# GpSimd makes the layer norms' reciprocal root as a power with one Newton step, in place of ScalarE's root and VectorE's reciprocal

**Trace summary.** How to read it: one execution, slowest core, us unless ns; L and a number is a source line. 1 busy time by engine, 2 the same in 40 slices (tenths; PEclk the granted TensorE clock), 3 DMA queues, 4 the chain that set the end, 5 groups by cost and what they waited for, 6 DMA issues and landing times.

```text
span 490.4 us, 8758 instructions
## 1 busy us (share of the span) xinstructions
PE 394.3 (80%) x2696; PEld 268.9 (55%) x2696; DVE 351.4 (72%) x521; ACT 293.4 (60%) x476; POOL 196.2 (40%) x346
## 2 busy tenths in 40 slices
PE   1679999697999947258778888888888676999995
PEld 1557778686878847123434444444444375755553
DVE  4787674547773377599989999999999647554443
ACT  3534431641323326188979989889989944287770
POOL 0755641303530011574434344333334360068882
PEclk9989999987999997655555555555555568899998
DMA  8811000000000019569999999999999910075522
GB/s 291 335 43 43 2 1 1 0 1 0 1 1 1 1 31 214 89 117 172 192 167 188 192 183 193 191 183 195 184 184 189 183 32 2 5 255 175 171 88 86
DMA packets 146552, 56.18 MB, mean 115 GB/s; under 512 B 134992, under 2 KB 143056, under 8 KB 145888
## 3 DMA queue, kind: packets, MB, share of 16 engines
q1 hardware_dynamic: 146528, 55.87, 52.0%
HBM read 21.19 MB, written 1.11 MB: 45 GB/s over the span
## 4 chain that ended last, share of the span: by engine, by line
PE 45%; DVE 20%; DMA 15%; issue 11%; ACT 5%; POOL 2%; SPq 1%; DVEq 0%; POOLq 0%; ACTq 0%
DMA pT<-pu 13%; PE psum L1125 7%; DVE smax L1009 7%; PE psum L1126 6%; PE psum L1127 6%; PE psum L1174 5%; PE psum L1391 4%; PE psum L1414 3%; PE psum L1288 3%; PE psum L1392 3%; PE psum L1145 3%; ACT pu L724 3%; DVE pl L794 2%; PE psum L1304 2%; DMA toki<-in_tok 2%
## 5 line engine op out<-in xcount | busy, mean ns | idle before, releaser
L724 ACT ACTIVATE pu<-psum,smax,qsh 128x1024 uint16<-128x1024 f32 x128 | 153.4, 1202 | 22.2 <-POOL smax L357 13.8
L1009 DVE TENSOR_REDUCE smax<-psum 128x1 f32<-128x1024 f32 x128 | 153.7, 1219 | 12.2 <-POOL qsh L524 5.6
L1304 PE MATMUL psum<-kT,qT 64*128 64x512 bf16 x256 | 77.6, 605 | 27.4 <-ACT pu L724 22.2
L1288 PEld LDWEIGHTS psum<-vint,pT 128*128 128x128 f16 x1024 | 46.8, 106 | 70.8 <-issue 46.9
L357 POOL TENSOR_SCALAR smax<-smax,nqsh 128x1 f32<-128x1 f32 x120 | 32.1, 267 | 100.5 <-DVE smax L1009 100.4
L1288 PE MATMUL psum<-vint,pT 128*128 (+1 forms) x1024 | 61.0, 179 | 13.7 <-DMA pT<-pu 13.5
L595 POOL TENSOR_TENSOR hp<-hp,wb 128x512 f32<-128x512 f32 x32 | 40.4, 1286 | 40.2 <-DMA wb<-router_rows 33.2
L837 DVE TENSOR_TENSOR prod<-gate_s,psum 128x512 f32<-128x512 f32 x34 | 23.3, 685 | 42.7 <-POOL gate_s L472 16.1
L1101 DVE TENSOR_TENSOR hp<-sq,psum 128x512 f32<-128x512 f32 x32 | 20.8, 686 | 25.9 <-ACT sq L784 25.0
L1304 PEld LDWEIGHTS psum<-kT,qT 64*128 64x128 bf16 x256 | 13.5, 101 | 42.3 <-ACT pu L724 31.4
L644 ACT ACTIVATE gate_s<-psum 128x512 f32<-128x512 f32 x34 | 20.2, 595 | 25.6 <-PE psum L1127 25.6
(11 more groups left out here) (206 smaller groups left out, 864.5 us busy)
## 6 DMA issues: line engine op xcount, KB each, us to landing
wb<-router_rows SPq DMA_DIRECT2D x16, 512.0 KB, 3.8
cps<-in_cpw SPq DMA_DIRECT2D x3, 1024.0 KB, 12.5
X<-in_x SPq DMA_DIRECT2D x2, 512.0 KB, 4.1
craw<-in_ctx_t SPq DMA_DIRECT2D x1, 1024.0 KB, 7.8
tab<-in_table SPq DMA_DIRECT2D x1, 1024.0 KB, 10.5
side<-in_upper SPq DMA_DIRECT2D x1, 1024.0 KB, 14.5
e1raw<-in_rwg_t SPq DMA_DIRECT2D x2, 512.0 KB, 8.8
e1raw<-in_rw_t SPq DMA_DIRECT2D x2, 512.0 KB, 9.5
```

What stands on the lines that cost most here:

```text
L724: act.activation(part(pu, n, t), scores[slot(n, t)], ACT.Exp, bias=smax[t % 4][:, 1:2], scale=qsh[n % 3][:, t:t + 1], accum_out=zsum[n % 3 ...
L1009: dve.reduce_max(smax[t % 4][:, 0:1], scores[slot(n, t)], AX.X).then_inc(S["reduced"], 1)
L1288: mm = pe.matmul(mixed[:, t * HD:(t + 1) * HD], p[:, c * P:(c + 1) * P], vint[:, c, bass.ds(h * HD, HD)], start=c == 0, stop=c == NT - 1)
L1304: mm = pe.matmul(scores[slot(n, t)][:, b * HALF:(b + 1) * HALF], qT[n % 3][rows, t * P:(t + 1) * P], kT[n % 3][rows, :], start=True, stop= ...
```

**Timings so far.**

- median of 3 runs: 491.35 us (491.1 to 493.02)
- the profiled execution: 492.21 us, span 490.4 us
- mean granted TensorE clock: 0.763
- busy share: TensorE 80%, VectorE 72%, ScalarE 60%, GpSimd 40%

**Task.**

```python
def _layernorm(x, axis=-1, eps=1e-05):
    m = jnp.mean(x, axis=axis, keepdims=True)
    v = jnp.var(x, axis=axis, keepdims=True)
    return (x - m) / jnp.sqrt(v + eps)
...
    x = x + _L0_xattn_ref(_layernorm(x, axis=-1), itok_BxS_13_99985, ctx_2048, ctx_2048, ctx_2048)
    x = x + _L0_ffn_ref(_layernorm(x, axis=-1), L0_ffn_gate_cp, L0_ffn_up_cp, L0_ffn_down_cp)
    x = x + _L1_xattn_ref(_layernorm(x, axis=-1), ctx_2048, L1_xattn_Wq, L1_xattn_bq, L1_xattn_Wkv, L1_xattn_bkv, L1_xattn_Wp, L1_xattn_bp)
    x = x + _L1_ffn_ref(_layernorm(x, axis=-1), L1_ffn_sw1, L1_ffn_swg, L1_ffn_sw2, L1_ffn_rw1, L1_ffn_rwg, L1_ffn_rw2, L1_ffn_Wg, L1_ffn_Wdown, L1_ffn_Wup, L1_ffn_biases)
```

**Change tried.** GpSimd gets a function `root`: it adds eps to the variance, raises that to the power -0.5, and refines the result with one Newton step, six instructions in a chain on tiles of 128x8, each waiting for the one before it. ScalarE's `root` and VectorE's reciprocal are gone. On GpSimd, `root(0)` stands behind the cast of the identity (which waits for the identity's load) and ahead of cl; `root(1)` ahead of the key bias, which now also waits for the shift of norm 1; `root(2)` ahead of the cleared tiles; `root(3)` behind the low halves of the experts' weights.

```diff
--- before.py
+++ after.py
@@ -182,6 +182,8 @@
         std = place("", "std", [P, NT], FP32)
         shift = place("", "shift", [P, NT], FP32)
         rstd = place("", "rstd", [P, NT], FP32)
+        newton = place("", "newton", [P, NT], FP32)
+        nhalf = place("", "nhalf", [P, NT], FP32)
         eps = place("", "eps", [P, 1], FP32)
         kparts = place("", "kparts", [P, NT, 3, D + HD], BF16)
         vint = place("", "vint", [P, NT, D], FP16)
@@ -303,7 +305,7 @@
         S = {n: sem(n) for n in (
             "x_in0", "x_in1", "ident_in", "identb", "ctx_in", "tok_in", "cp_in0", "cp_in1", "cp_in2", "u_in", "tab_in", "side_in", "wkv_in", "wq_in", "moe_in",
             "e1_in", "wrow_out", "wb_in0", "wb_in1", "wb_in2", "wb_in3", "out_done",
-            "zeroed", "filled", "drained", "vec_own", "act_own", "summed", "residual",
+            "zeroed", "filled", "drained", "vec_own", "act_own", "pool_own", "summed", "residual",
             "variance", "std_ready", "scales_ready", "norm_ready", "norm_rest", "norm_high", "ctx_high", "ctx_low", "mask_ready",
             "activated", "masked", "high_ready", "low_ready",
             "control", "control_high", "control_low", "selected", "piece_high",
@@ -442,7 +444,20 @@
 
         @block.gpsimd
         def _(pool):
+            mine = Chain(pool, S["pool_own"])
             pool.memset(eps[:, :], EPS).then_inc(S["zeroed"], 1)
+            mine.mark(pool.memset(nhalf[:, :], -0.5))
+
+            def root(layer):
+
+                pool.wait_ge(S["variance"], 2 * layer + 2)
+                mine.link(pool.tensor_scalar(std[:, :], mv[:, :, 1], EPS, None, ALU.add))
+                mine.link(pool.tensor_tensor(rstd[:, :], std[:, :], nhalf[:, :], ALU.pow))
+                mine.link(pool.tensor_tensor(newton[:, :], rstd[:, :], rstd[:, :], ALU.mult))
+                mine.link(pool.tensor_tensor(newton[:, :], newton[:, :], std[:, :], ALU.mult))
+                mine.link(pool.tensor_scalar(newton[:, :], newton[:, :], -0.5, 1.5, ALU.mult, ALU.add))
+                pool.tensor_tensor(rstd[:, :], rstd[:, :], newton[:, :], ALU.mult).then_inc(S["std_ready"], 1)
+
             pool.wait_ge(S["ident_in"], 16)
             pool.tensor_copy(idb[:, :], idf[:, :]).then_inc(S["identb"], 1)
 
@@ -459,6 +474,7 @@
                 pool.tensor_tensor(df[k % 2][:, :], half(tab[:, c, :], h), half(cps[m % 2][:, c, :], h),
                                    ALU.mult).then_inc(S["control"], 1)
 
+            root(0)
             pool.wait_ge(S["ctx_high"], 1)
             pool.tensor_tensor(cl[:, :, :], craw[:, :, :], plain(ch[:, :, :]), ALU.subtract).then_inc(S["ctx_low"], 1)
             control(0)
@@ -474,7 +490,8 @@
                 elif entry[0] == "spline" and entry[1] + 2 < 12:
                     control(entry[1] + 2)
                 elif entry == ("norm", 1, 0):
-
+                    root(1)
+                    pool.wait_ge(S["scales_ready"], 2)
                     pool.wait_ge(S["kv_plain"], 4)
                     pool.wait_ge(S["wkv_in"], 48)
                     pool.tensor_tensor(kraw[:, :, :], kraw[:, :, :],
@@ -493,6 +510,7 @@
                                    ALU.subtract).then_inc(S["k_steps"], 1)
 
 
+            root(2)
             pool.wait_ge(S["residual"], 2)
             pool.memset(xq[:, :, :], 0.0).then_inc(S["zeroed"], 1)
             pool.memset(xk[:, :, :], 0.0).then_inc(S["zeroed"], 1)
@@ -587,6 +605,9 @@
                 rows = e1[LAT:P, 4 * g:4 * g + 4, :, :].rearrange("p e m n -> p (e m n)")
                 low(rows, e1raw[LAT:P, 4 * g:4 * g + 4, :, :].rearrange("p e m n -> p (e m n)"), rows, 7 + g, "e1_low")
 
+            pool.wait_ge(S["e1_low"], 4)
+            root(3)
+
             for k in range(HALVES):
                 e, u = k // 2, k % 4
                 if k % 2 == 0:
@@ -623,12 +644,6 @@
                     act.wait_ge(S["summed"], j - NH + 1)
                 copy(ph[j % NH][:, :], prod[j % NH][:, :], "high_ready")
 
-            def root(layer):
-                act.wait_ge(S["variance"], 2 * layer + 2)
-                if layer == 0:
-                    act.wait_ge(S["zeroed"], 1)
-                act.activation(std[:, :], mv[:, :, 1], ACT.Sqrt, bias=eps[:, :]).then_inc(S["std_ready"], 1)
-
             def normalise_rest(layer):
 
                 act.wait_ge(S["scales_ready"], layer + 1)
@@ -648,7 +663,6 @@
                 act.wait_ge(S["filled"], n + 1)
                 copy(half(hh[:, q % 2, :], q // 2), bank[n % RING], "norm_high")
 
-            root(0)
             act.wait_ge(S["ctx_in"], 16)
             copy(ch[:, :, :], craw[:, :, :], "ctx_high")
             for entry in ORDER[:ATTENTION]:
@@ -656,8 +670,6 @@
                 if kind == "norm":
                     layer, q = entry[1:]
                     if q == 0:
-                        if layer > 1:
-                            root(layer)
                         normalise_rest(layer)
                         if layer == 2:
                             act.wait_ge(S["wq_in"], 32)
@@ -689,8 +701,6 @@
                 elif kind in ("key", "value"):
 
                     q = entry[1]
-                    if entry == ("value", 0):
-                        root(1)
                     act.wait_ge(S["filled"], n + 1)
                     if kind == "key":
                         if q == 0:
@@ -749,7 +759,6 @@
                 n = FIRST[("oturn", q)]
                 act.wait_ge(S["filled"], n + 1)
                 copy(half(hh[:, q % 2, :], q // 2), bank[n % RING], "o_high", scale=sv[:, q % 2:q % 2 + 1])
-            root(3)
             normalise_rest(3)
 
             act.wait_ge(S["built"], 8 * (HEADS + 1))
@@ -805,7 +814,6 @@
             def norm(layer):
 
                 dve.wait_ge(S["std_ready"], layer + 1)
-                own.link(dve.reciprocal(rstd[:, :], std[:, :]))
                 dve.scalar_tensor_tensor(shift[:, :], mv[:, :, 0], -1.0, rstd[:, :],
                                          ALU.mult, ALU.mult).then_inc(S["scales_ready"], 1)
                 for t in range(4):
```

**Forecast.** The prediction took the serial path around each norm, and where GpSimd's chain stands, to set the cost. Norms 0 to 3 add 3.7, 0.1, 1.9 and 1.3 us, in sum +7.0, so 498.4 us, range 493.5 to 502.5.

**Effect.** Change in run time: +3.0%.

| | before | after |
|---|---|---|
| median | 492.09 us (491.1 to 493.4, 6 runs) | 506.59 us (505.45 to 510.33, 6 runs) |
| ratio to before | | 1.0303, 95% interval 1.0275 to 1.0332 |
| span of the profiled execution | 490.4 us | 505.6 us |
| mean granted TensorE clock | 0.763 | 0.754 |

The kernel is 3% slower. The forecast was 498.4 us with a range to 502.5: the side was right, the size was half of what came. A run more than 1.5% above the fastest of its kernel counts as slow; ratios to before leave such runs out, medians take them in.

The account below looks back on a forecast made before the run.

Parts of the forecast that it names:

- The serial path: Around each norm, moments, root, reciprocal, shift, tiles, transposes and first product are serial; the pure chain adds 1.3 us a norm.
- Blocking: A long GpSimd instruction such as cl holds VectorE up until it ends; norm 0's shift waits until about 17.2 us.
- the power's size: In GpSimd's chain, a power no slower than the other small instructions, 193 to 267 ns; six linked ones take 2.0 us.
- the sum: All four norms: their added times come to +7.0 us, so 498.4 us.
- norm 2: 1.3 us of chain, and part of the cleared tiles' 2.1 us now meets shift and tiles: +1.9 us.
- a slow power: In the chain of every norm, a slow power would cost three or four times its excess; no size was given.
- Norm 0: Root ends near 12.2 us, tiles at 18.7; the first product moves from 18.1 to about 21.8: +3.7 us.
- Norm 1: Shift done near 90.6 us; the key bias stops the tiles until about 95.2, ending at 96.2 as before: +0.1 us.
- "keeps its turn" case: In norm 1 VectorE ends its tiles near 92.2 us, giving 3.9 us back; part of the faster case, chance 0.05.
- Norm 3: The pure chain's extra length alone: +1.3 us.

Follow-up runs that it names:

- tiles first: The kernel after, with GpSimd holding its next long instructions in norms 0 to 2 until VectorE has written its four normalised tiles; 497.18 us, ratio to before 1.0106.

**Why the direction was right and the size wrong.**

**The main cause.** The change puts the norms' root into GpSimd's instruction stream, and the instructions that follow it there stop VectorE's shift and normalised tiles. With GpSimd made to wait until VectorE's four tiles were written, and nothing else altered, the kernel took 497.18 us instead of 506.59: 9.4 of the 14.5 us. By the traces 8.3 us of this lie in the stages of norms 0 to 2, where the waits stand. The other 1.2 us lie in the stage of norm 3, where nothing was altered and the granted clock was higher (0.78 for 0.56 from 9 to 14 us behind the tiles). What is left is the chain itself and its late start in norm 0: that kernel was still 4.7 us slower than the kernel before on the same chip (492.47). From moments to shift norms 2 and 3 take 3.3 us where ScalarE's root and VectorE's reciprocal took 0.6, and norm 0, where the chain stands behind the cast of the identity, takes 5.4. The forecast had this blocking in norms 0 to 2; the larger part of what it missed is the chain's length.

**The serial path: right.** The forecast said that moments, root, shift, tiles and transposes follow each other with no slack. With norm 3 alone changed, where no GpSimd work stands beside it, the kernel took 495.7 us against 492.5, 3.2 us for 2.7 us more of chain. What the forecast had no term for is what the stretch behind the chain does; see norm 3 below.

**Blocking: right in kind.** The forecast read from cl (the 4.9 us subtraction for the low half of the context) and from the mask beside it that a long GpSimd instruction holds VectorE until it ends. After, the shift of norm 0 took 4.44 us and ended with cl, and one tile of norm 1 took 4.6 us beside the key bias. The Trainium skill, page "SBUF — State Buffer", section "Who interferes with whom", says that VectorE and GpSimd share a port pair that one instruction holds for its whole length. The Trainium skill says there as well that a VectorE instruction with two SBUF inputs contends with a GpSimd instruction that reads SBUF, and not with one that only writes it. This case agrees: beside cl, which reads SBUF, the shift with its two inputs took 4.44 us, and beside the clearing of a tile in norm 2 it took 0.17 us.

**The step that failed: the power's size.** The forecast took the power as no slower than the 193 to 267 ns of GpSimd's other small instructions and the chain as 2.0 us. The power took 1.67 us, and moments to shift about 3.3. The remaining five, 0.20 to 0.25 us each with 0.08 us for each link, were as estimated: with a product in the power's place moments to shift was 1.8 us. The mis-sized term is about 1.1 us in norms 0 and 1 (the chain of norm 0 ended at 13.3 us instead of 12.2) and 1.3 to 1.4 us in norms 2 and 3: about 5 us of the 8 us that the sum was short, and in norm 2 all of the 1.3 us. With a product in the power's place the last norm's tiles ended 5.9 us earlier than in the changed kernel; how much of this reaches the kernel's time is open, as told below. The forecast said that a slow power would cost three or four times its excess but gave it no price. An excess of 1.4 us alone, four times over, would have led past the range's upper end, 4.1 us above the forecast. No row of the kernel before showed a power, so it was the least safe term.

**Norm 0: short by 2.1 us.** The forecast let cl alone stop VectorE there. After cl two of GpSimd's control products came between the tiles, which took 3.35 us instead of 1.38, and the chain ended 1.1 us later than forecast. The tiles ended at 21.0 us instead of 18.7. With only norm 0's root on GpSimd the kernel took 497.65 us against 492.47.

**Norm 1: short by 1.8 us.** The trade was seen: the shift that took 2.75 us beside the key bias (a 4.5 us addition of GpSimd) is free, and the tiles wait instead. But moments to the end of the tiles took 8.9 us, 1.1 us more than forecast, for the chain was longer; the other 0.7 us isn't traced. With GpSimd waiting for the tiles, this norm's stage was 2.7 us shorter than before the change (91.9 us for 94.6), a gain that the order of the instructions threw away. The "keeps its turn" case of the forecast, where VectorE would go on through the tiles, didn't happen: GpSimd's instruction got in after the first.

**Norm 3: short by 3.0 us.** Of this 1.4 us is the power, and 1.6 us lies behind the tiles. There TensorE had been idle for 7.6 us instead of 4.9, and the granted clock was 0.79 instead of 0.92 in ten microseconds of the same stage. The forecast had no term for the clock. The longer idle stretch is not shown to be the reason: with GpSimd waiting for the tiles TensorE was idle there for 7.8 us, and the clock from 9 to 14 us behind the tiles was 0.78 for the changed kernel's 0.56, and the stretch 79.7 us for 81.0.

**What stays open.** What the power alone is worth at the end. A second power in each chain added 7.2 us to the four chains and 9.6 us to the median (8.9 us by the ratios to the kernel before). A product in the power's place saved 5.9 us up to the last norm's tiles, but the median only fell by 1.8 us, from 506.6 to 504.8. By the ratios to the kernel before (1.022 for 1.030) it fell by 4.1 us, with so few runs that anything from 1 to 7 us is possible. With GpSimd waiting for the tiles as well it fell by 0.5 us, from 497.2 to 496.7, and three of ten runs were 5 us faster than the other seven. For the product alone the trace shows the clock at 0.50 for 14 us behind the last norm, and a stretch 2.6 us longer. Kernels with the product normalise with constants, so that their matmuls work on other values; but the kernel with the second power, which works on the true values, shows the same 14 us at 0.50, so the constants aren't needed for it. Nor does the idle time ahead settle it: TensorE was idle for 6.3 us in the kernel with the product, less than the 7.6 us of the changed kernel. Why the clock rises early in some executions and late in others isn't shown.

**What to carry to other kernels.**

A small chain that moves to another engine brings that engine's next instruction with it. Before moving it, list what the engine does right behind it, and whether that can stop the consumer; a wait for the consumer in front of the long instruction gave back 9.4 of 14.5 us here. And an operation that no row of the profile shows deserves a wide bound, not the price of its neighbours: the power took eight times as long as a product of the same 128x8 tile.

**What the runs showed of the hardware.**

- GpSimd's power: 1.67 us for 128x8 values in fp32, against 0.20 us for a product and 0.25 us for an addition of a constant. Linked instructions follow each other with 0.08 us between them.
- Two control products of GpSimd and four tiles of VectorE took turns: 2.54 and 3.35 us, where the tiles alone take 1.38; the longest of the tiles took 1.43 us for 0.41.
- Of four tiles issued back to back, the second was held up by a GpSimd addition that began after the first had: 4.6 us for 0.41.
- Clearing tiles on GpSimd stretched four tiles of VectorE from 1.38 to 2.67 us.
- From 3.4 to 9 us behind the last norm's tiles the granted clock was 0.80 (before), 0.79 (after), 0.77 (norm 3 alone), 0.80 (tiles first) or 0.50 (the product in the power's place, and the power twice). The stretch to the end took 79.4, 81.0, 81.1, 79.7, 83.6 and 83.7 us in this order.
